# W loaded twice, with the LoRA delta added by accumulating DMAs instead of by VectorE

### What is the reference?

```python
# x: [64, 32, 512], W: [512, 512], A: [64, 512], B: [512, 64], codebook: 64 levels
delta = lora_B @ lora_A * 0.5
cb = codebook / max(abs(codebook))
scale = exp(scale_log)                                  # one per row and group of 128
norm = (W + delta).reshape(512, 4, 128) / scale
thresholds = (cb[:-1] + cb[1:]) * 0.5
quantized = cb[searchsorted(thresholds, norm, side='left')]
w = (quantized - norm) + norm
x = x + x @ ((w * scale).reshape(512, 512) + delta).T
x = x + einsum('bct,bcd->bdt', x, experts[token])       # the expert of each of the 64 rows
```

### Which lines change?

W is loaded twice, into `wg` and into `fixed`. GpSimd issues DMAs that add `delta` to what stands in their destination: once for each block of `wg`, twice, one after the other, for each block of `fixed`. VectorE's addition of W and delta and its making of `fixed` are left out. `low_z` of pair 5 goes from TensorE and ScalarE to VectorE. One pair of dummy matmuls at the start is left out. The loads are in another order, and ScalarE's work around pair 7 as well.

```diff
-WARM_UP = 6
+WARM_UP = 5
-DVE_LOW = (6, 7)
+DVE_LOW = (5, 6, 7)
...
-            def load_w(u):
-                sp.dma_start(w_sb[:, u], weight[u * P:(u + 1) * P]).then_inc(w_in[u], 16)
+            def load_w(dst, u, done):
+                sp.dma_start(dst[:, u], weight[u * P:(u + 1) * P]).then_inc(done[u], 16)

             load_x(0)
-            load_w(0)
+            load_w(wg, 0, w_in)
             load_x(1)
+            load_w(fixed, 0, w_again)
             load_x(2)
-            load_w(1)
+            load_w(wg, 1, w_in)
             load_x(3)
...
             load_x(4)
-            load_w(2)
-            load_w(3)
             load_x(5)
+            load_w(fixed, 1, w_again)
             load_x(6)
             load_x(7)
+            load_w(wg, 2, w_in)
+            load_w(fixed, 2, w_again)
+            load_w(wg, 3, w_in)
+            load_w(fixed, 3, w_again)
...
+            def add_delta(dst, u, done):
+                pool.dma_start(dst[:, u], delta[:, u], accum_op=ALU.add).then_inc(done[u], 16)
+
+            def add_to_wg(u):
+                pool.wait_ge(w_in[u], 16)
+                pool.wait_ge(delta_ready, u + 1)
+                add_delta(wg, u, wg_ready)
+
+            def add_to_fixed(u):
+                pool.wait_ge(w_again[u], 16)
+                add_delta(fixed, u, fixed_in)
+
+            def add_again(u):
+                pool.wait_ge(fixed_in[u], 16)
+                add_delta(fixed, u, fixed_in)
+
+            add_to_wg(0)
+            add_to_fixed(0)
+            add_again(0)
+            add_to_wg(1)
+
             pool.wait_ge(levels_counted, 1)
...
+            add_to_fixed(1)
+            add_to_wg(2)
+            add_again(1)
+            add_to_wg(3)
+            add_to_fixed(2)
+            add_to_fixed(3)
+            add_again(2)
+            add_again(3)
...
-            for p in range(PAIRS):
-                round_z(p)
-                if p >= 1 and p - 1 not in DVE_LOW:
-                    low_z(p - 1)
-                if p == PAIRS - 2:
-                    high_m(0)
...
+            round_z(5)
+            low_z(4)
+            round_z(6)
+            high_m(0)
             raise_links(1)
+            round_z(7)
             raise_links(2)
...
+                if n == 1:
+                    pe.wait_ge(z_lo_ready[DVE_LOW[0]], 1)
...
-            def add_lora(u):
-                dve.wait_ge(w_in[u], 16)
-                dve.wait_ge(delta_ready, u + 1)
-                V.tensor_tensor(wg[:, u], w_sb[:, u], delta[:, u], ALU.add).then_inc(wg_ready[u], 1)
-
             def normalize(u):
-                dve.wait_ge(wg_ready[u], 1)
+                dve.wait_ge(wg_ready[u], 16)
...
-                made[u] = run(V.scalar_tensor_tensor(fixed[:, u], delta[:, u], 2.0, w_sb[:, u], ALU.mult, ALU.add))
-
             def add_identity(u):
                 own = fixed[:, u, u * P:(u + 1) * P]
-                need(made[u])
+                dve.wait_ge(fixed_in[u], 32)
                 V.tensor_tensor(own, own, ident[:], ALU.add).then_inc(fixed_made, 1)
...
             for u in range(1, OC):
-                add_lora(u)
                 normalize(u)
                 start_chains(u)
+                if u == 1:
+                    low_z(DVE_LOW[0])
                 low_m(u - 1)
-                make_fixed(u)
                 cut_links(u, 1)
                 if u == 1:
-                    low_z(DVE_LOW[0])
+                    low_z(DVE_LOW[1])
                 add_identity(u)
                 cut_links(u, 2)
                 if u == 1:
-                    low_z(DVE_LOW[1])
+                    low_z(DVE_LOW[2])
                 make_eff(u, add_chains(u, cut_links(u, 3)))
```

More of the change, by code:

```diff
@@ L61, in build @@
         x_sb = sb("x_sb", [P, RT, T])
-        w_sb = sb("w_sb", [P, OC, T])
         lora_sb = sb("lora_sb", [P, T + O])
@@ L133, in build @@
         tok_in = sem("tok_in")
-        w_in = [sem(f"w_in{u}") for u in range(OC)]
         x_in = [sem(f"x_in{i}") for i in range(PAIRS)]
@@ L156, in build @@
         scaled = sem("scaled")
+        w_in = [sem(f"w_in{u}") for u in range(OC)]
+        w_again = [sem(f"w_again{u}") for u in range(OC)]
+        fixed_in = [sem(f"fixed_in{u}") for u in range(OC)]
         wg_ready = [sem(f"wg_ready{u}") for u in range(OC)]
@@ L341, in _ @@
                 nc.scalar.activation(own_block(q, 0), turned_block(q, 0), ACT.Copy).then_inc(act_blocks_ready, 1)
-            keep_delta(0)
-            for u in range(1, OC):
+            for u in range(OC):
                 keep_delta(u)
@@ L353, in _, with raise_links @@
             links = [0]
-            def raise_links(i):
-                for chain in range(CHAINS):
+            def raise_links(i, chains=range(CHAINS)):
+                for chain in chains:
                     s = chain * LINKS + i
@@ L370, in copy_out @@
                 nc.scalar.activation(out_sb[:, n], out_bank(n), ACT.Copy).then_inc(out_copied, 1)
-            for p in range(PAIRS):
-                round_z(p)
-                if p >= 1 and p - 1 not in DVE_LOW:
-                    low_z(p - 1)
-                if p == PAIRS - 2:
-                    high_m(0)
+            round_z(0)
+            round_z(1)
+            low_z(0)
+            round_z(2)
+            low_z(1)
+            round_z(3)
+            low_z(2)
+            round_z(4)
+            low_z(3)
+            round_z(5)
+            low_z(4)
+            round_z(6)
+            high_m(0)
             raise_links(1)
+            round_z(7)
             raise_links(2)
@@ L633, in normalize @@
                                 ).then_inc(normed[u], 1)
-            made = {}
-            def make_fixed(u):
-                made[u] = run(V.scalar_tensor_tensor(fixed[:, u], delta[:, u], 2.0, w_sb[:, u], ALU.mult, ALU.add))
             def add_identity(u):
                 own = fixed[:, u, u * P:(u + 1) * P]
-                need(made[u])
+                dve.wait_ge(fixed_in[u], 32)
                 V.tensor_tensor(own, own, ident[:], ALU.add).then_inc(fixed_made, 1)
@@ L693, in add_plain @@
                 stepped.append(step_over(u, 2))
-                add_identity(u)
                 for s in range(1, SLOTS):
@@ L699, in add_plain @@
                         stepped.append(step_over(u, s + 2))
+                add_identity(u)
                 return a
@@ L719, in _ @@
             dve.wait_ge(ident_ready, 1)
-            add_lora(0)
             normalize(0)
```

### What does the profiler show before the change?

How to read it: one execution, slowest core, us unless ns; L and a number is a source line. 1 busy time by engine, 2 the same in 40 slices (tenths; PEclk the granted TensorE clock), 3 DMA queues, 4 the chain that set the end, 5 groups by cost and what they waited for, 6 DMA issues and landing times.

```text
span 76.2 us, 1126 instructions
## 1 busy us (share of the span) xinstructions
PE 72.1 (95%) x382; PEld 59.6 (78%) x382; DVE 56.4 (74%) x158; ACT 44.8 (59%) x65; POOL 1.9 (3%) x9
## 2 busy tenths in 40 slices
PE   4999999999999999999899999999999999999950
PEld 4943499999999988888477888788888788888940
DVE  4679999999999999999999989999989430000000
ACT  1997935988888988693057791357990350330420
POOL 4500000000000000000000000000000000000000
PEclk9999999999999999999999999999999999999999
DMA  0789999999100000033303034123033123033142
GB/s 13 190 301 376 393 347 241 367 386 374 44 0 9 0 0 0 0 138 138 138 9 138 0 117 162 41 97 138 0 138 138 44 94 138 10 137 138 57 150 69
DMA packets 6614, 10.03 MB, mean 132 GB/s; under 512 B 1744, under 2 KB 2032, under 8 KB 6608
## 3 DMA queue, kind: packets, MB, share of 16 engines
q1 hardware_dynamic: 6416, 9.90, 37.6%
q10 hardware_dynamic: 192, 0.06, 0.4%
HBM read 5.63 MB, written 4.19 MB: 129 GB/s over the span
## 4 chain that ended last, share of the span: by engine, by line
PE 53%; DVE 41%; issue 1%; ACT 1%; DVEq 0%
PE ps L454 45%; DVE acc L697 6%; DVE kept L668 5%; DVE jump L684 5%; PE ps L406 4%; DVE z_lo L654 3%; PE ps L449 2%; PE ps L496 2%; DVE match L617 2%; DVE norm L631 2%; DVE eff L716 2%; DVE wg L626 2%; DVE fixed L639 2%; DVE turned_pick L577 1%; DVE kept L661 1%
## 5 line engine op out<-in xcount | busy, mean ns | idle before, releaser
L454 PE MATMUL ps<-z_hi,m_lo 128*128 128x512 f32 (+1 forms) x68 | 17.8, 383 | 0.0
L454 PE MATMUL ps<-z_lo,m_hi 128*128 128x512 f32 (+1 forms) x68 | 17.5, 380 | 0.0
L454 PE MATMUL ps<-z_hi,m_hi 128*128 128x512 f32 (+1 forms) x68 | 17.4, 377 | 0.0
L370 ACT ACTIVATE x_sb<-ps 128x512 f32<-128x512 f32 x15 | 8.9, 592 | 12.7 <-PE ps L454 12.7
L431 PEld LDWEIGHTS ps<-blocks,x_sb 128*128 128x128 f32 x128 | 15.4, 192 | 1.0 <-issue 0.5
L431 PE MATMUL ps<-blocks,x_sb 128*128 128x128 f32 x128 | 15.6, 275 | 0.0
L454 PEld LDWEIGHTS ps<-z_lo,m_hi 128*128 128x128 f32 x68 | 12.1, 188 | 2.8 <-ACT m_hi L365 0.6
L454 PEld LDWEIGHTS ps<-z_hi,m_hi 128*128 128x128 f32 x68 | 12.4, 188 | 2.4
L454 PEld LDWEIGHTS ps<-z_hi,m_lo 128*128 128x128 f32 x68 | 12.1, 189 | 2.4 <-DVE m_lo L648 0.3
L360 ACT ACTIVATE raised<-kept,top_step 128x512 f32<-128x512 f32 x18 | 12.2, 719 | 2.4 <-DVE kept L668 2.4
L668 DVE SCALAR_TENSOR_TENSOR kept<-norm,top,raised 128x512 f32<-128x512 f32 x18 | 12.7, 747 | 0.7 <-ACT raised L360 0.7
(11 more groups left out here) (79 smaller groups left out, 57.0 us busy)
## 6 DMA issues: line engine op xcount, KB each, us to landing
x_sb<-in_x SPq DMA_DIRECT2D x8, 512.0 KB, 7.0
out<-x_sb SPq DMA_DIRECT2D x15, 256.0 KB, 2.5
w_sb<-in_weight SPq DMA_DIRECT2D x4, 256.0 KB, 6.1
lora_sb<-in_lora SPq DMA_DIRECT2D x1, 256.0 KB, 3.6
out<-x_sb SPq DMA_DIRECT2D x2, 128.0 KB, 1.9
blocks<-turned_pick SPq DMA_DIRECT2D x4, 32.0 KB, 5.3
halves<-in_experts SPq DMA_DIRECT2D x1, 64.0 KB, 1.9
levels_sb<-in_levels ACTq DMA_DIRECT2D x1, 40.0 KB, 2.2
```

What stands on the lines that cost most here:

```text
L370: nc.scalar.activation(out_sb[:, n], out_bank(n), ACT.Copy).then_inc(out_copied, 1)
L454: made = nc.tensor.matmul(dst, mm[:, u, g * P:(g + 1) * P], zz[:, g, n_cols], start=first and g == 0, stop=last and g == G - 1)
```

### What were the times without the change?

| | before |
|---|---|
| median of 3 runs | 77.79 us (77.66 to 78.11) |
| profiled execution | 77.97 us, its span 76.2 us |
| TensorE matmul busy | 72.1 us (95%) |
| VectorE busy | 56.4 us (74%) |
| ScalarE busy | 44.8 us (59%) |
| GpSimd busy | 1.9 us (3%) |
| DMA bytes | 10.03 MB |
| granted TensorE clock | 1.00 over the whole span |

### Faster or slower?

Slower: a run takes 3.0% more time than it did.

| | before | after |
|---|---|---|
| median | 77.82 us (77.66 to 78.11, 4 runs) | 80.10 us (79.71 to 80.80, 4 runs) |
| profiled execution, its span | 77.97 us, 76.2 us | 79.71 us, 77.9 us |
| DMA bytes | 10.03 MB | 14.22 MB |
| VectorE busy | 56.4 us | 52.9 us |

The change makes the kernel slower: the ratio is 1.030, 95% interval 1.022 to 1.038.

The account below looks back on a forecast made before the run. It took TensorE to bound the kernel from about 9 us, except one wait for VectorE at the second block's turn. VectorE gains about 1.2 us, TensorE 1.9; the smaller decides: 77.8 - 1.2 = 76.6 us, 8 in 10 between 75.9 and 78.2.

Parts of the forecast that it names:

- the third remainder: VectorE's path to the second eff: a third z_lo (`low_z` of pair 5) adds 1.13 us, 1.21 less overlap.
- The accumulating transfer has 4.3 us, and I expect it to be up to 1 us late: First sum of W and delta: delta leaves ScalarE at about 8.3 us, VectorE wants the sum at about 12.6.
- the early start: Start of the kernel: VectorE's path, like TensorE's, was taken to begin 0.49 us earlier.
- The later blocks have many us to spare, the doubled delta too: Adding transfers after the first sum: later blocks, the second W and the doubled delta have many us to spare.
- VectorE's path gains 2.4 us and pays 1.13 us for a third remainder: Up to the second eff: addition and fixed part fall away in both blocks; last eff 1.75 us earlier with early start.
- The smaller one decides: At the second block's turn: VectorE gains about 1.2 us, TensorE would gain 1.9; the smaller sets the total.
- TensorE would gain 1.9 us: Up to the second block's turn: 0.55 and 0.49 us less work, about 0.9 us of stall gone; at most.
- the 0.55 us of the subtraction: TensorE before the second turn: last high-part subtraction dropped, two matmuls of 0.71 us less overlap, about 0.55 us.
- the dummy pair's 0.49 us: TensorE's start: one dummy pair of six in 2.93 us dropped, saving about 0.49 us.
- The rival: First accumulating transfer takes 7 us between saturated loads, sum 2.7 us late, all behind shifts: 78.8 us; slower overall 0.19.

### Why was the prediction wrong?

The prediction was 76.6 us (75.9 to 78.2), faster; measured were 80.1 us against 77.8, slower by 3.0% (2.2 to 3.8%). The main cause: the adding DMAs deliver the sums and the fixed part of blocks 0 and 1 later than VectorE would have made them. VectorE stands 3.48 us in three waits for them, and TensorE then waits for VectorE. Two runs show it. With block 0's additions put back on VectorE (and its second load of W left out), and all else of the change kept, the kernel took 77.3 us, 2.8 us less than the change and 0.3 less than the kernel before. With the adding DMAs alone, without the third remainder on VectorE and with all six dummy pairs, it took 79.8 us, 2.2 us above the kernel before.

- **"The accumulating transfer has 4.3 us, and I expect it to be up to 1 us late": the step that failed.** It took 6.6 us from its issue at 8.7 us, and VectorE stood 2.52 us. (The 4.3 us took the early start for VectorE's wish and not for delta; from the issue to the wish it was 4.2 us, so that this mattered little.) This wait alone is more than what three spared additions (1.8 us) and the earlier start (0.26 us instead of the 0.49 counted) give.
- **"The later blocks have many us to spare, the doubled delta too": failed as well.** The prediction costed one transfer, not the queue of four. Two additions to the same tile must follow one another, GpSimd waits for the first in its program order, and the sum of block 1 stood behind it: issued at 18.4 us, landed at 27.45. VectorE waited another 0.37 us for the fixed part and 0.59 us for the second sum. The order by itself is little of it: issued ahead of that wait, the second sum came in time, but the wait for the fixed part grew to 1.12 us, and the two together were longer (1.12 against 0.96 us). For blocks 2 and 3 the sentence held: no wait of VectorE for them is in the trace.
- **"VectorE's path gains 2.4 us and pays 1.13 us for a third remainder": right in size.** With the early start that is 1.5 us, and with the three waits of 3.48 us it gives a second `eff` (the effective weight of the second block) 1.95 us later; measured were 1.89.
- **"The smaller one decides", with the second `eff` as the only place where TensorE waits for VectorE: incomplete.** TensorE also needs `m_lo`, the low part of the first block's weight, and the change puts the third remainder ahead of it on VectorE. It came 2.60 us later than before, 1.46 by the later normalise and 1.14 by the remainder. TensorE stood 0.90 us for it at 30.99 us, and the chain that ended last runs from there through TensorE. With the third remainder, one dummy pair fewer and ScalarE's new order, but all sums made by VectorE, this hole was 0.81 us, and the kernel was 1.1 us slower than before.
- **"TensorE would gain 1.9 us": right only as a bound, and too large.** In that same kernel the first turn stood at 25.13 us instead of 25.62. 0.13 of these 0.49 us were there when z began, so that 0.36 of the 0.55 us of the subtraction show, and they were given back before `m_lo` and the second turn, both VectorE's. In the change the dummy pair's 0.49 us did not come: z began at 9.44 us, before at 9.43.
- **The rival ("the first transfer takes 7 us, the sum comes at 15.3 us, 78.8 us") named the right mechanism** and had the landing time to a tenth. Its time is 1.3 us too low: it left out the second and third wait (0.96 us) and counted 0.23 us too much for the earlier start.

The dummy pair is read in the timeline of TensorE's weight loads, before and then after:

```profile
5.48 0.34 PEld L411 LDWEIGHTS ps<-lora_sb 128*128 128x128 f32 x1 [0.30 <-issue]
6.34 0.27 PEld L411 LDWEIGHTS ps<-lora_sb 128*128 128x128 f32 x1 [0.52 <-issue]
6.85 0.19 PEld L411 LDWEIGHTS ps<-lora_sb 128*128 128x128 f32 x1 [0.24 <-issue]
```

```profile
5.22 0.34 PEld L454 LDWEIGHTS ps<-lora_sb 128*128 128x128 f32 x1 [0.44 <-issue]
6.07 0.34 PEld L454 LDWEIGHTS ps<-lora_sb 128*128 128x128 f32 x1 [0.52 <-issue]
6.86 0.19 PEld L454 LDWEIGHTS ps<-lora_sb 128*128 128x128 f32 x1 [0.45 <-issue]
7.29 0.19 PEld L454 LDWEIGHTS ps<-lora_sb 128*128 128x128 f32 x1 [0.24 <-issue]
```

The first matmuls of the LoRA product (L411 before, L454 after) stand 0.85 us apart, the later ones 0.43. The product began 0.26 us earlier after, but the pace doubled later: before, the matmuls at 6.34 and 6.85 us are 0.51 us apart, after, those at 6.07 and 6.86 are 0.79 apart, and the gain is gone. The moment of this change is no property of the dummy pairs. In the six kernels with five pairs z began at 8.53 to 9.44 us, in the two with six at 9.04 and 9.43. So no run here shows what one pair is worth for TensorE. The profile's granted clock reads 1.00 here in both kernels; the pace is all that shows the change, and what makes it stays open.

Why was the first transfer so slow? Two things were tried, and neither alone explains it. As a plain copy it took 6.5 us. With six of eight x loads left out it took 5.9 us, though other loads filled the engines there. The 16 engines' busy share over it was 0.9 or more in these two kernels and in the change, and 0.63 over a transfer of the same kind that took 3.3 us, so sharing them is the likely cause, argued from these rows and not isolated. For the transfers after it both the load and the adding count: each of those two kernels, measured once each, ended about 1 us nearer to the kernel before, 1.3 and 1.4 us above it instead of 2.3, and lost the waits for the fixed part and the second sum. The Trainium skill, "DMA: Bandwidth & Descriptors", section "SWDGE vs HWDGE vs iDMA", says that the transfers GpSimd issues and those of the hardware queues have their own internal queues, between which each engine goes round. That would make the first addition share with the loads rather than stand behind all of them. The profile lists them as two queues, and the 6.6 us, beside loads of x and W of 7.6 to 9.0 us, fit it but don't prove it. The same page's fit for a transfer issued by GpSimd (section "Anatomy of one DMA"), about 2.0 us and the bytes over 436 GB/s, gives 2.6 us for 256 KB as an estimate. The least loaded copy took 2.2 us, less than that, and the least loaded addition 3.3; so in this kernel about half of the first addition's 6.6 us is more than it takes with little beside it.

Was it VectorE that held up GpSimd's issuing? The Trainium skill, "SBUF — State Buffer", section "SBUF: two separate sides", warns that some operations of VectorE keep GpSimd from writing the descriptors of its DMAs. The issues of the eight additions to `fixed` took 0.86 us in the median and one of them 1.91; with copies it was 0.54. But VectorE was at work beside them, so that the rows have nothing to compare with, and they don't show the writing apart: no run here separates it.

### What carries over to other kernels?

Work moved from an engine on the critical chain to a DMA is free only if its result lands before it is wanted: price it from issue to landing at the load the engines have in that stretch (here 6.6 to 9.0 us, against 3.3 in a quiet one), not by bytes, and price the whole queue of such transfers with its order. Give the DMA the blocks that have many us to spare and leave the first on the engine: that split turned a loss of 2.3 us into a gain of 0.3. And before work is moved onto an engine, ask whether what frees it arrives in time, and what stands behind it there; the third remainder on VectorE, with one dummy pair fewer and ScalarE's other order, costs 1.1 us where nothing frees VectorE.

### What did the runs show of the hardware that was not expected?

- A DMA that adds holds the 16 engines twice as long as one that copies the same 3.15 MB: 23.1% of a span of 77.9 us against 11.5% of 76.8. The quickest landed in 3.3 and 2.2 us. Issuing one took GpSimd 0.86 us in the median, one that copies 0.54.
- In the busy stretch of the loads the first such DMA took about the same whether it added or copied, 6.6 and 6.5 us.
- The moment at which TensorE's matmuls doubled their pace differed among kernels with the same number of dummy pairs: with five, z began at 8.53 to 9.44 us, with six at 9.04 and 9.43. The granted clock in the profile reads 1.00 there in all of them.
- With four loads and twelve additions more a load of x came 0.38 us too late for TensorE at 18.5 us; before it hadn't waited for x. With the same loads and additions and only two of these in the other order there was no such wait.
